# A DLRM tower on one core: the last tile's pairs laid out by TensorE, the last half in one pass, and the last tables in other rooms

**Profiler page.** How to read it: one execution, slowest core, us unless ns; L and a number is a source line. 1 busy time by engine, 2 the same in 40 slices (tenths; PEclk the granted TensorE clock), 3 DMA queues, 4 the chain that set the end, 5 groups by cost and what they waited for, 6 DMA issues and landing times.

```text
span 417.0 us, 14831 instructions
## 1 busy us (share of the span) xinstructions
PE 359.8 (86%) x6278; PEld 341.4 (82%) x6278; DVE 230.0 (55%) x698; ACT 156.0 (37%) x415; POOL 279.7 (67%) x290
## 2 busy tenths in 40 slices
PE   0777755997999899999998999899998999898687
PEld 0676654897999899979997998799987988787676
DVE  6557278683767478637763784557664853110010
ACT  2322434342534344344433542445234434262222
POOL 6777776777777777777777777777777777712000
PEclk9998968999999999999999999999999999899655
DMA  7964584355535354436453545354544433312000
GB/s 175 223 171 129 143 241 112 87 134 131 113 86 134 107 117 99 127 91 138 98 133 84 139 89 143 89 130 103 130 102 115 112 85 95 98 33 55 7 0 0
DMA packets 36013, 45.88 MB, mean 110 GB/s; under 512 B 17910, under 2 KB 28093, under 8 KB 35948
## 3 DMA queue, kind: packets, MB, share of 16 engines
q1 hardware_dynamic: 26907, 26.44, 22.8%
q0 software_dynamic: 9040, 18.50, 21.7%
HBM read 38.09 MB, written 6.82 MB: 108 GB/s over the span
## 4 chain that ended last, share of the span: by engine, by line
PE 75%; DMA 8%; issue 6%; DVE 4%; ACT 2%; POOL 2%; SPq 2%; ACTq 0%; POOLq 0%
PE look_ps L533 32%; PE gram_ps L552 15%; PE turn_ps L516 7%; PE shared_ps L559 6%; PE shared_ps L560 6%; PE shared_ps L561 6%; DMA stage<-in_W_top 3%; DMA rows<-in_tbl,idx 2%; DVE masks L785 2%; PE shared_ps L602 2%; POOL rows L498 2%; DMA ids_b<-in_ids_t 1%; DVE table_lo L771 1%; DMA products<-gram 1%; DMA out_y<-whole 1%
## 5 line engine op out<-in xcount | busy, mean ns | idle before, releaser
L498 POOL DMA_INDIRECT rows<-in_tbl,idx x278 | 276.4, 994 | 88.2 <-issue 78.5
L785 DVE TENSOR_SCALAR masks<-ids_b,row_no 125x256 fp32r<-125x256 int32 x610 | 188.3, 376 | 62.7 <-PE look_ps L533 55.5
L533 PE MATMUL look_ps<-masks,table_hi 125*128 125x256 f32 x610 | 169.3, 309 | 23.2 <-DVE table_lo L771 13.2
L533 PE MATMUL look_ps<-masks,table_lo 125*128 125x256 f32 x610 | 159.8, 293 | 1.0 <-issue 1.0
L533 PEld LDWEIGHTS look_ps<-masks,table_hi 125*128 125x128 f32 x610 | 122.6, 201 | 27.8 <-DVE masks L785 11.7
L533 PEld LDWEIGHTS look_ps<-masks,table_lo 125*128 125x128 f32 x610 | 123.2, 202 | 0.0
L552 PE MATMUL gram_ps<-xt 128*26 128x26 f32 x4096 | 67.4, 219 | 17.3 <-issue 14.4
L552 PEld LDWEIGHTS gram_ps<-xt 128*26 128x26 f32 x4096 | 62.5, 148 | 23.4 <-issue 16.4
L664 ACT COPY xt<-turn_ps 128x512 f32<-128x512 f32 (+2 forms) x82 | 42.8, 526 | 26.4 <-PE turn_ps L516 26.3
L516 PE MATMUL turn_ps<-ident,rows 128*128 128x128 f32 x278 | 46.4, 285 | 5.9 <-DMA rows<-in_tbl,idx 4.7
L674 ACT COPY xt<-look_ps 128x128 f32<-128x128 f32 x138 | 30.0, 270 | 49.6 <-PE look_ps L533 45.1
(11 more groups left out here) (54 smaller groups left out, 248.8 us busy)
## 6 DMA issues: line engine op xcount, KB each, us to landing
ids_b<-in_ids_t SPq DMA_DIRECT2D x69, 125.0 KB
products<-gram SPq DMA_DIRECT2D x15, 416.0 KB
rows<-in_tbl,idx POOLq DMA_INDIRECT x278
xt<-in_tbl SPq DMA_DIRECT2D x4, 560.0 KB
stage<-in_tbl SPq DMA_DIRECT2D x3, 448.0 KB
dense_x<-in_dense_t SPq DMA_DIRECT2D x8, 128.0 KB, 3.5
early<-in_tbl SPq DMA_DIRECT2D x2, 448.0 KB
stage<-in_w1z SPq DMA_DIRECT2D x1, 768.0 KB
```

The source lines that it names most:

```text
L498: pool.indirect_dma_start(rows[:, m % RING, k, :], None, tables[f], bass.IndirectOffsetOnAxis(ap=idx[:, t % 4, f:f + 1], axis=0),).then_in ...
L533: last = nc.tensor.matmul(look_ps[:, v % 2, 0:HS], (table_hi, table_lo)[part][:, table_at[f] + e * PART[f] + k, :], masks[:, m % MASKS, k, :],
L785: last = nc.vector.tensor_scalar(masks[:, m % MASKS, k, :], ids_b[:, v % IDS, :], row_no[:, row_kind[LOOKED[f]], at:at + 1], None, ALU.is_ ...
```

**Starting point.**

| what | before |
|---|---|
| time, median of 3 runs (lowest, highest) | 417.73 us (415.0, 417.76) |
| the profiled execution: time, span | 418.95 us, 417.0 us |
| mean granted TensorE clock | 0.947 |
| TensorE matmul, weight load busy | 359.8 us (86%), 341.4 us (82%) |
| VectorE, ScalarE, GpSimd busy | 230.0 us, 156.0 us, 279.7 us |
| TensorE busy in 100 to 200 us, 200 to 300 us | 96.36 us, 95.80 us |
| TensorE busy in 0 to 80 us | 49.15 us |
| 278 gathers on GpSimd: busy, idle of the engine before them, of it issue | 276.4 us, 88.2 us, 78.5 us |
| end of the last gather's issue on GpSimd | 366.24 us |
| last product of the last tile, end of the span | 377.9 us, 417.0 us |

**Computes.**

```python
e = jnp.stack([tbl_0[ids[:, 0]], ..., tbl_25[ids[:, 25]]], axis=1)      # (2048, 26, 128)
combined = jnp.concatenate([e, r_dense_x[:, None, :]], axis=1)           # (2048, 27, 128)
interact = jnp.einsum('bfd,bgd->bfg', combined, combined)
z = interact[:, triu_i, triu_j]                                          # 351 pairs, k=1
h = jnp.concatenate([z, r_dense_x], axis=1)                              # (2048, 479)
h = jnp.maximum(h @ W_top1 + b_top1, 0.0)                                # 479 x 512
h = jnp.maximum(h @ W_top2 + b_top2, 0.0)                                # 512 x 256
y = h @ W_top3                                                           # 256 x 1
```

**Modification.**

1. The last tile's pairs no longer go through DRAM. TensorE multiplies slices of `gram` (as data) with a shifted identity (`mover`, as weights): 36 fp32 matmuls of up to 26 rows by 128, each with 3 x 32 columns or fewer, which land in four PSUM banks in the layout of `pairs`. One ScalarE copy and three VectorE subtractions then make the two parts.
2. The last two tiles are one pass of 256 samples. The dense part of layer 1 is done ahead of and behind the moving; layer 2 of that pass takes the first three of four hidden parts for both outputs before it waits for the fourth. Layers 2 and 3 of the half before come ahead of the last tile's products.
3. The last two tables arrive in the rooms of the first two (`early`), not in `late`, and so wait for tables 0 and 1 to be split and not for 5 and 6; their ids are asked for behind all tables. The weights stay behind the ids in the queue; the small vectors behind them and all that follows now wait for the last table to be split. The first look-up of the second half waits for seven split tables and not for nine, the first copy to `gram` for nine and not for two.
4. In the first half, where no half before has layers to run, the second tile's turns now stand from the first gap between the look-ups on; tile 0's turns follow every look-up but the first.

```diff
-ROOM_OF = {7: 5, 8: 6}
+ROOM_OF = {7: 0, 8: 1}
+IN_XT = 6
...
-UPPER_AT = {0: [2], 1: [3], 2: [4], 3: [5]}
-LOWER_AT = {(0, 0): [1], (1, 0): [2], (2, 0): [3], (3, 0): [4], (4, 0): [5], (5, 1): [6, 7, 8]}
+UPPER_AT = {("L", 0): 2, ("L", 1): 3, ("L", 2): 4, ("L", 3): 5, ("T", 3): 6, ("L", 5): 7, ("T", 5): 8}
+LOWER_AT = {(0, 0): 1, (1, 0): 2, (2, 0): 3, (3, 0): 4, (4, 0): 5, (4, 1): 6, (5, 0): 7, (5, 1): 8}
...
-        if n not in (2, 4):
+        if n > 0:
             yield "T", 0, next(turns)
...
-    between = [[("G", a, r) for r in range(ROUNDS)] + pairs(), layer(0), layer(1), turn(b, 0), layer(2), turn(b, 1),
-               layer(3), turn(b, 2), layer(4) + turn(b, 3), turn(b, 4, 5) + [("S", h, KZ)], [("G", b, 0)], [("G", b, 1)],
-               turn(ahead, 0), layer(5), turn(ahead, 1), turn(ahead, 2), turn(ahead, 3) + layer(6), turn(ahead, 4)]
+    first, second = [("G", a, r) for r in range(ROUNDS)], [("G", b, r) for r in range(ROUNDS)]
+    if h == 0:
+        between = [first, turn(b, 0), turn(b, 1), [], turn(b, 2), [], turn(b, 3), [], turn(b, 4),
+                   turn(b, 5) + [("S", h, KZ)], second[:1], second[1:],
+                   turn(ahead, 0), [], turn(ahead, 1), [], turn(ahead, 2), turn(ahead, 3, 4)]
+    elif h < LAST:
...
+    else:
+        between = [first + pairs(), layer(0), turn(b, 0), layer(1), layer(2), turn(b, 1), layer(3), turn(b, 2),
+                   layer(4, 5), turn(b, 3), layer(6), [("S", h, KZ)], turn(b, 4), second]
...
     yield "D", LAST, 0
-    for p in (LAST - 1, LAST):
-        for t in range(KZ):
-            yield "S", p, t
-        for u in range(USES):
-            yield "E", p, u
+    yield "W", TILES - 1, 0
+    yield "D", LAST, 1
+    for t in range(KZ):
+        yield "S", LAST, t
+    yield "V", LAST, 0
+    for u in range(USES):
+        yield "E", LAST, u
...
             for i in range(FIRST, NL):
                 load_table(i)
-                next_ids(sp, i)
-            for v in range(NL, FIRST + IDS):
+            for v in range(FIRST, FIRST + IDS):
                 next_ids(sp, v)
...
+            sp.wait_ge(s_table_lo, NL)
+            sp.sem_inc(s_load_open, 1)
...
-                    act.wait_ge(s_table_lo, NL)
+                    act.wait_ge(s_table_lo, IN_XT + 1)
...
+            def move_pairs(t):
+
+                pe.wait_ge(s_mover, 1)
+                pe.wait_ge(s_gram_taken, (t + 1) * ROUNDS)
                 pe.wait_ge(s_look_taken, len(LOOKS))
                 pe.wait_ge(s_xt, len(ALL_BATCHES))
...
+                for top in BANDS:
+                    z, n = PLACE[top][1], min(KZ, top)
+                    for q in range(Q):
+                        at = q * APART
+                        last = nc.tensor.matmul(side_ps[:, q, (KZ - n) * GROUPS:KZ * GROUPS],
+                                                mover[at:at + top, P - z:2 * P - z],
+                                                gram[at:at + top, t % 2, top - n:top, :].rearrange("p j g -> p (j g)"),
+                                                start=top == BANDS[0], stop=top == BANDS[-1])
+                last.then_inc(s_moved, 1)
...
+                ahead = N1 - 1 if h == LAST else 0
+                if n == 0:
+                    for t in range(ahead):
+                        pe.wait_ge(s_split, splits(h, K1 + t))
+                        for m in range(N2):
+                            add_hidden(h, t, m, out_of(h, L20 + m))
+                for t in range(ahead, N1):
...
+            def upper_shifted():
+
+                act.wait_ge(s_moved, 1)
+                nc.scalar.copy(z_hi[:, 0:KZ, P:HS].rearrange("p t (q g) -> p t q g", q=Q),
+                               side_ps[:, :, 0:KZ * GROUPS].rearrange("p q (t g) -> p t q g", t=KZ)).then_inc(s_z_upper, 1)
...
+            def split_shifted():
+
+                dve.wait_ge(s_z_upper, uppers(LAST, KZ - 1) + 1)
+                for t in range(KZ):
+                    lower(by_quad(z_lo[:, t, P:HS]), side_ps[:, :, t * GROUPS:(t + 1) * GROUPS],
+                          by_quad(z_hi[:, t, P:HS])).then_inc(s_split, 1)
```

More of the change, by code:

```diff
@@ L151, in pairs @@
         return [("S", h - 1, t) for t in range(KZ) if h > 0]
-    between = [[("G", a, r) for r in range(ROUNDS)] + pairs(), layer(0), layer(1), turn(b, 0), layer(2), turn(b, 1),
-               layer(3), turn(b, 2), layer(4) + turn(b, 3), turn(b, 4, 5) + [("S", h, KZ)], [("G", b, 0)], [("G", b, 1)],
-               turn(ahead, 0), layer(5), turn(ahead, 1), turn(ahead, 2), turn(ahead, 3) + layer(6), turn(ahead, 4)]
+    first, second = [("G", a, r) for r in range(ROUNDS)], [("G", b, r) for r in range(ROUNDS)]
[4 more added lines that the diff above has]
+    elif h < LAST:
+        between = [first + pairs(), layer(0), layer(1), turn(b, 0), layer(2), turn(b, 1),
+                   layer(3), turn(b, 2), layer(4) + turn(b, 3), turn(b, 4) + [("S", h, KZ)], second[:1], second[1:],
+                   turn(ahead, 0), layer(5), turn(ahead, 1), turn(ahead, 2), turn(ahead, 3) + layer(6), turn(ahead, 4)]
+    else:
+        between = [first + pairs(), layer(0), turn(b, 0), layer(1), layer(2), turn(b, 1), layer(3), turn(b, 2),
+                   layer(4, 5), turn(b, 3), layer(6), [("S", h, KZ)], turn(b, 4), second]
     for some in between:
@@ L203, in build @@
         h2 = whole
-        def score_row(p):
-            return whole[0:1, 1, P:HS] if p == LAST - 1 else whole[0:1, 1, 0:width(p)]
+        y_row = whole[0:1, 1, :]
         pairs = sb("pairs", [P, HALF * Q, KZ, GROUPS])
@@ L274, in build @@
         s_aside = sem("s_aside")
-        s_aside_pool = sem("s_aside_pool")
         s_pairs = [sem(f"s_pairs{k}") for k in range(HALF)]
-        s_pairs_pool = sem("s_pairs_pool")
+        s_no_mover = sem("s_no_mover")
+        s_mover = sem("s_mover")
+        s_moved = sem("s_moved")
         s_shared = sem("s_shared")
@@ L288, in out_of @@
         def out_of(p, u):
[L290 to L296, removed]
+            if p == LAST and u in (2, 3):
+                return gram_ps[:, u - 2, 0:HS]
+            return shared_ps[:, use_no(p, u) % 2, 0:HS]
         def uppers(p, t):
-            i = 0 if t == KZ else t + 1
-            return p * K1 + i + 1 if p < LAST else p * K1 + i
+            return p * K1 + (0 if t == KZ else t + 1) + 1
         def splits(p, i):
-            if p == LAST and i == 0:
-                p = LAST - 1
-            return p * SPLITS + i + 1 if p < LAST else p * SPLITS + i
+            return p * SPLITS + i + 1 + (KZ if p == LAST and i > 0 else 0)
         def batch_no(t, b):
@@ L325, in by_sample, with tiles_of @@
             return x.rearrange("p (k q g) -> p k g q", k=HALF, q=Q)
-        def pairs_of(p, t):
-            at = {LAST - 1: slice(0, Q), LAST: slice(Q, HALF * Q)}.get(p, slice(0, HALF * Q))
-            return pairs[:, at, t, :]
+        def tiles_of(p):
+            return HALF if p < LAST else HALF - 1
         def use_no(h, u):
@@ L370, in open_aside, with put_aside @@
             eng.sem_inc(s_load_open, 1)
-        def put_aside(eng, t, halves, done):
-            for lo, hi in halves:
-                eng.dma_start(products[t % 2, lo:hi, :, :], gram[lo:hi, t % 2, :, :]).then_inc(done, 16)
+        def put_aside(eng, t):
+            eng.dma_start(products[t % 2, :, :, :], gram[:, t % 2, :, :]).then_inc(s_aside, 16)
         def open_pairs(eng, t):
[L379 to L383, removed]
+            eng.wait_ge(s_aside, (t + 1) * 16)
             if t < 2:
@@ L458, in _ @@
                     open_aside(sp, n)
-                    put_aside(sp, n, ASIDE, s_aside)
+                    put_aside(sp, n)
                     assert waiting is None
                     waiting = n, GET_AFTER, BANDS
[L462 to L467, removed]
                 elif kind == "S" and i == KZ and n + 1 < HALVES:
@@ L561, in split_products, with layer1 @@
                 return nc.tensor.matmul(out, w_lo, x_hi, start=False, stop=stop)
-            def layer1(p, n, out):
-                if n == 0 and p == 0:
+            def layer1(h, n, out):
+                if n == 0 and h == 0:
                     pe.wait_ge(s_w_lo, 3)
-                at, cs = slice(n * P, (n + 1) * P), columns(p)
+                at = slice(n * P, (n + 1) * P)
                 for i, t in enumerate((KZ, *range(KZ))):
-                    if p == LAST and t == KZ:
+                    if h == LAST and t == KZ:
@@ L569, in layer1, with dense_parts @@
                         continue
                     if n == 0:
-                        pe.wait_ge(s_split, splits(p, i))
+                        pe.wait_ge(s_split, splits(h, i))
                     last = split_products(out, (w1_hi[:, t, at], w1_lo[:, t, at]),
-                                          (z_hi[:, t, cs], z_lo[:, t, cs]), i == 0, i == KZ)
+                                          (z_hi[:, t, :], z_lo[:, t, :]), i == 0, i == KZ)
                 return last
-            def dense_part(p):
```

(107 more changed lines are left out.)

35 lines of the change are left out of this document (13 added, 22 removed).

**Outcome.** The kernel now needs 5.6% less time.

| what | before | after |
|---|---|---|
| time, median | 416.89 us (4 runs, 415.0 to 417.76) | 393.01 us (4 runs, 391.88 to 395.0) |
| ratio to before, 95% interval | | 0.9438 [0.9383, 0.9493] |
| the profiled execution: time, span | 418.95 us, 417.0 us | 392.52 us, 390.7 us |
| last product of the last tile, end of the span | 377.9 us, 417.0 us | 372.55 us, 390.7 us |
| the tail, from the one to the other | 39.1 us | 18.2 us |

The change makes the kernel 23.9 us faster (5.6%). Medians and ratios are of fast runs only; one execution of the kernel before, 419.9 us, was slow and is left out beside the experiments 5 and 6.

What follows compares the result with a forecast made beforehand. TensorE was taken as the bound from 80 to 372 us, over 95% busy and unchanged. From 417.7 us, less 15 (tail), plus 3 (work moved ahead), less 4.5 (start), it forecast 401 us, range 394 to 410 us.

Steps and rivals of the forecast that it cites:

- the sum for the tail: Behind the last tile's products: 20 us at full clock, 34 us at half, taken as 24 us, giving back 15 us.
- Moving priced at 7 us: In the tail: 36 fp32 matmuls of 96 columns, at 0.51 us for 256 columns, take 6.9 us.
- Half clock priced at 4 us: In the tail: gaps of about 1 us bring part to half clock, so 24 us in place of 20 us.
- The rest of the tail: At full clock: gram copy 0.7, copy and split 1.1, layer 1 4.1, layer 2 3.0, outputs 0.6, layer 3 1.0, store 2.8 us.
- The start, 4 to 5 us: Before 80 us: the weights' DMA goes some 8 us sooner, of which 4 to 5 us are gained.
- The bound by GpSimd's gathers: Behind the start: gathers run back to back and end only 5 us ahead of their turns, limiting the start's gain.
- Work moved ahead of the last products, 3 us: Layers 2 and 3 of the half before, put ahead of the last products, cost about 3 us there.
- The way to no gain: Moving's 72 bare weight loads at half clock (15 us), whole tail at half clock (35 us), start nothing: 418 us, not faster.

Runs made afterwards that it cites:

- experiments 5 and 6: 5: old kernel, last two passes' layer 1 and 2 matmuls made 256 columns wide, 409.7 us. 6: new kernel with the old start put back, 397.67 us.

**Why the prediction was wrong: the time lay below the range.**

The forecast was 401 us with a range of 394 to 410 us; it came out at 393.0 us. The direction, the two places and the order of size of each term were right. What failed is the sum for the tail, the stretch behind the last tile's products: forecast 24 us, measured 18.2 us. Two of its terms were too dear, the moving (7 us, measured 3.5), where the matmuls were taken to run one behind the other and ran side by side, and the half clock (4 us, measured 1.6). The rest of the miss, some 2 us, is mostly the start, which brought 5 to 7 us and not 4.5.

**What caused the gain.** The stretch behind the last tile's products shrank from 39.1 to 18.2 us, which is 21.0 of the 26.3 us between the two profiles. The largest part is TensorE's clock (8.7 us), then the trip through DRAM (8.0 us). The parts are read from the tails of four kernels, in the order given here; another order could share them out otherwise. With the last two passes' matmuls made 256 columns wide, and nothing else changed in the old kernel, the tail was 30.4 us: 8.7 us were the clock, which stood at 0.50 from 390 us to the end with 128-column matmuls and came back after 2.9 us with wide ones. With one pass, the new order and the start of the new kernel, but the pairs still through DRAM, the tail was 26.2 us: 4.2 us for one pass in the place of two, with the wait of 3.19 us for the store of the scores of the half before gone and that half's last matmuls moved ahead; these were not measured apart. With the pairs moved by TensorE it was 18.2 us: 8.0 us for 3.5 us of matmuls in the place of a trip in which TensorE had waited 10.48 us. The new start brought 5 to 7 us more (with the old start put back, 397.7 us), and the matmuls moved ahead of the last products took 3 us or more back. The medians differ by 23.9 us, 2.4 less than the two profiles: the profiled execution of the old kernel was late by some 3 to 4 us ahead of the tail, against two profiles of kernels that are the same up to there.

**Moving priced at 7 us: wrong, 3.5 us.** The step took fp32's price per column and 36 matmuls one behind the other. They don't run one behind the other: they work on four groups of 32 rows in turn. With the same matmuls ordered group by group the moving took 10.08 us, 6.3 of them at half clock, and the kernel 399.9 us. At full clock that order would take about 6.9 us, an estimate from these figures: the price of each matmul was right, the order of one behind the other was not. The Trainium skill, "TensorE: Matmul & The Clock Gate", Part 3 (Packing small matmuls), says that matmuls in different row groups of the array run concurrently, and gives 3.07 times for four of them. The traces here agree that they overlap, with a smaller factor: 6.9 to 3.5 us is 2.0 times, or 2.6 without the 0.79 us in which TensorE stood idle within the moving. Whether rows alone do it is not shown, as each group of rows also had a PSUM bank of its own.

**Half clock priced at 4 us: too dear by about 2 us.** The forecast knew the tail at full clock (20 us) and at half (34 us), saw the clock at 0.50 in the old tail, and took a third of the way. (By the windows the old tail was at half clock from 389.9 us on, for 27 of its 39.1 us, and not for the whole of it.) The new tail was at half clock for 3.5 us, in which 16 matmuls took 0.1 us more each, 1.6 us. What the step missed is that the old tail's clock was not only a matter of gaps. Three kernels with 256-column matmuls had idle times of 2.8, 3.2 and 10.5 us ahead of layer 1 or within it, and each had its clock back within 3 to 6 us of work. In the one of them where ScalarE made its copy of the moved pairs seven times and not once, the added idle time of some 3 us cost 2.7 us of tail and no more. In the old kernel with the store's wait removed, the clock fell without a gap of over 1 us and stayed down for the 12.5 us to the end, the first 8.8 of them unbroken 128-column matmuls.

**The rest of the tail: right.** Copy of the last products 0.8 us (0.7 forecast), copy and split 1.0 us (1.1), layer 2 2.9 us (3.0), its outputs 0.8 us (0.6), layer 3 1.1 us (1.0). Score and store took 2.15 us (2.8). Layer 1 took 5.95 us: 4.1 us forecast, the half clock's 1.6 us, and 0.25 us. In sum 18.2 us against 24 us.

**The start, 4 to 5 us: right in kind, somewhat low.** The weights' DMA went out 8 us sooner as forecast, but ScalarE took the weights only 5.5 us sooner: it no longer waited for them, and a load of 23 us, of ids that VectorE makes its masks from, stood in the chain of waits instead, with the look-ups behind it. The lead held through the long middle stretch. (The forecast called TensorE over 95% busy there; by the windows it was 88 to 96% up to 350 us and 78 and 92% in the two windows behind, and the sum does not hang on it.) The bound by GpSimd's gathers did not bite: the last gather ended 5.0 us earlier (361.28 us), and TensorE's turns waited 0.3 us in all for rows behind 80 us.

**Work moved ahead of the last products, 3 us: right in size.** The new kernel was 8.33 us ahead at the last copy of tile 14's products and 5.31 us ahead at that of tile 15's, 3.0 us less; against the two other profiles of the old kernel's order it lost 4.5 and 4.7 us there. What moved is the second output of layer 2 and layer 3, not the whole of both.

**The way to no gain** needed bare weight loads at half clock in the moving (15 us). The order by groups shows that it was not a wild price: 10.08 us with part at half clock, about 14 us all at half, by the same estimate. But the kernel does not have that order.

What stays open: why the clock fell in the old kernel without the store's wait at the moment it did, and why it stays down with narrow matmuls. That the width decides whether it comes back is shown by one run that changed the width alone; widths in between were not tried.

**What to carry to other kernels.**

Splitting the last batch in two so that the first part fills a wait can cost more than the wait: here it halved the columns, a 128-column matmul with a weight load of its own came as seldom as a 256-column one (every 0.11 us at full clock), and the clock stayed down. Look at the tail of a profile for a clock of 0.50 with TensorE busy (89 and 96% here), and try wider matmuls as well as finer waits. A layout that goes through DRAM at the very end, 10 us here, can be replaced by a few small matmuls with a shifted identity, 8.0 us less here, and these should go round the groups of 32 rows, not group by group.

**What the runs showed of the hardware.**

- The clock stayed at 0.50 for the last 27 us of the old kernel, with fp32r matmuls of 128 columns: TensorE was 89% busy from 390 to 400 us, 96% from 400 to 410 us, and without a gap from 400.44 to 413.3 us. With the same number of matmuls, 256 columns wide, it was back after 2.9 us. More arithmetic made the tail 8.7 us shorter and the kernel some 5 us faster (2 to 8.5).
- The clock also fell in the middle of work: at 391 us among 128-column matmuls, with no idle time over 1 us in the 4 us before it (two of 0.55 and 0.99 us); at 354.0 us among 256-column ones in the new kernel, 0.9 us behind 0.81 us idle, and was back after 3.4 us; and at 377.1 us among the moving's matmuls group by group, after 3.8 us of them without a gap.
- 36 fp32 matmuls of up to 26 rows, 128 by 96 columns, took 3.5 us at full clock when neighbours sat in different groups of 32 rows (and PSUM banks), and 10.08 us, 6.3 of them at half clock, when they sat in the same.
- An ids load of 125 KB issued at 19.85 us among nine tables stood in the chain for 23.27 us, with the DMA share at 1.01 and 1.04 in the windows from 10 to 30 us.
